# A vision-transformer block on one core: the RMS sum of the FFN by squares and one f32 column instead of Gram matrices, and DMA transposes ahead of the FFN weights

## The chip, the cores and the metric

The kernel runs on one core of a Trainium2 chip. The metric is the device time of one execution in microseconds (us), lower is better. The engines are TensorE (PE in the profile; its weight loads are PEld), VectorE (DVE), ScalarE (ACT), GpSimd (POOL) and the SyncE queue (SP), which issues most DMAs.

## The reference

32 images of 3 x 112 x 112 pixels become 49 patch tokens of 768 pixels each. The rest works on 1568 tokens of width 256. `attn` is a linear-time attention with cumulative sums over the 49 tokens of an image.

```python
h = patches @ W.T + b                                  # 1568 x 256
h = h + attn(layernorm(h))                             # six projections, cumsums, a learned blend, LN, Wo
h = h + ffn(layernorm(h))

def ternary_linear(x, w):                              # w_up: 1024x256, w_down: 256x1024
    alpha = mean(abs(w))
    w_q = sign(w) * (abs(w) > 0.5 * alpha)
    rms = sqrt(sum(x * x, -1)) / sqrt(d)               # d is the width of x
    return (x / (rms + 1e-8)) @ w_q.T

def ffn(x):
    h = gelu(ternary_linear(x, w_up))
    return ternary_linear(h, w_down)                   # its rms is a sum over 1024 hidden values
```

## The kernel before, in words

All five engines run a program of their own, written out by hand as a list of calls at the end of each engine's block (`block.tensor`, `block.vector`, `block.scalar`, `block.gpsimd`, `block.sync`). They meet only at semaphores. The order of the calls is the schedule, and tables name which pair of PSUM banks each result lies in (`P01` to `P67`, in the trace all called `pair`). There are four pairs, so a pair must be read out before the next result takes it.

The tokens are handled in four groups g of eight images, 392 tokens each. From the attention's output on the tokens are cut in wide tiles of 128: three tiles for groups 0 to 2 (384 tokens), three and one of 32 rows for group 3 (416). Most operands are split into a high and a low f16 half (`x_h`, `x_l`), and each product takes two or three f16 matmuls.

The stages of a group:

- Embedding (`embed`, L1496): 6 chunks j of 128 pixels, six matmuls each. Groups 0 and 1 (the first half of the images) get their pixels by transposes on TensorE (`x_transposes`). Groups 2 and 3 get them by six DMA transposes (L429), two for each colour channel c, which overwrite the first half's `x_h` and `x_l`. So each of them waits until groups 0 and 1 have used that channel (`embedded`), and the embeddings of groups 2 and 3 wait for it (`x_flipped`). SP issues its DMAs in order: w_tok, the pixels, the attention weights, w_up (L419), w_down (L421), then the transposes.
- `h_bias` (L1036, half on ScalarE and half on VectorE), `h_to_T`, statistics (`stats_h`), `normalise_h` on ScalarE, `residual`, `x1_to_F`, and its split (`x1_heads`, `x1_rests`). The output bias is added to the residual by `bias_res` on GpSimd or by `biased_h` on VectorE; `BIASED_BY_POOL` says for which groups.
- Ternary weights: `weight_sums` (L692, ScalarE) sums the magnitudes, `weight_means` (L1558) adds them over partitions, `thresholds`, `ternary_below` (L1109) and `ternary` (L1114) round on VectorE, `ternary_to_F` transposes on TensorE and `ternary_copies` stores.
- Attention: projections (L1567), `pos_terms` (L1126), the cumulative sums as scans on VectorE (`scan_pos`, `scan_kv`, both L1175; `count_scan`, L1172), products and sums of them on GpSimd (`pos_products` L526, `pos_sum` L532, `kv_products` L538, `kv_sum`), powers on GpSimd (`pow_gc`, `pow_z`, `pow_h2`), `token_logits` (L1618, f32 matmuls of one column), `pos_to_T` and `kv_to_T` (L1520), `blend` (L1199), `z_to_F` (L1526), `attention_out` (L1658), `second_residual` (L1225), `stats_h2`, `normalise_h2`, `x2_to_F`, `x2_heads` and `x2_rests`.
- FFN: the 1024 hidden values come in four chunks q of 256. `ffn_up(g, q)` (L1674) writes a pair, `ffn_gelus` (L801, ScalarE) applies Gelu in place in PSUM, `hidden_heads` (L808, ScalarE) copies the high half out, and `hidden_rests` (L1250, VectorE) subtracts it for the low half and signals `g_rest`. Only then is the pair free. `ffn_down(g, q)` (L1697) accumulates over q.
- The RMS of the hidden values: `gram(g, chunks)` (L1687) multiplies each hidden tile by itself, 128 x 256 a matmul, high by high and high by low. `square_sums` (L1261, VectorE) takes the diagonal with a mask (`gmask`) and sums it. `pow_ss` on GpSimd, `output_factors` and `outputs` (L1281) follow.

`keep_warm` (L1453) and `fill_gap` (L1458) are matmuls into unused PSUM, where TensorE's list would leave it waiting.

```python
            def hidden_heads(g, q):
                act.wait_ge(gelu_done, NQ * g + q + 1)
                if g > 0:
                    act.wait_ge(down_read, NQ * (g - 1) + q + 1)
                    act.wait_ge(gram_read, NQ * (g - 1) + q + 1)
```

## Time and profile before

| what | value |
|---|---|
| median of 3 runs | 200.01 us (199.88 to 201.25) |
| the profiled execution's own time | 199.59 us |
| its span in the trace | 197.8 us |
| instructions in the trace | 3654 |
| mean granted TensorE clock | 0.995 of full |
| TensorE, VectorE, ScalarE, GpSimd busy | 187.6, 165.3, 126.7, 95.0 us |
| HBM read, written | 9.47 MB, 1.61 MB |

The span is what the trace covers. The profiled execution took 1.8 us more than its span. All rows are from this one execution, with times counted from the start of its span. Busy time of a matmul row includes its pipelined end, so back-to-back matmuls overlap in the rows: their pitch is the difference of their starts.

### The profile page before, as it was taken

How to read it: one execution, taken by the hardware profiler on the slowest of the kernel's cores; microseconds unless marked ns; L12 is line 12 of the kernel's file. 1: busy time of each engine (PE TensorE's matmuls, PEld its weight loads, DVE VectorE, ACT ScalarE, POOL GpSimd, SP SyncE). 2: the span in 40 equal slices, each digit the busy share in tenths (PEclk: the TensorE clock that was granted, in tenths of full speed). 3: DMA queues.
4: the chain of work that ended last, by engine and by line, in shares of the span. 5: the costliest groups of instructions: out<-in, count | busy, mean ns of one | idle time of the engine just before them, and what ended most of it. 6: DMA issues, size and time to landing. Idle time of an engine off the chain costs nothing.

```text
span 197.8 us, 3654 instructions
## 1 busy us (share of the span) xinstructions
PE 187.6 (95%) x1318; PEld 130.3 (66%) x1318; DVE 165.3 (84%) x385; ACT 126.7 (64%) x206; POOL 95.0 (48%) x67
## 2 busy tenths in 40 slices
PE   7799999899998999999999999899999999999991
PEld 2466567566665666665668767579859867875660
DVE  4277989799989999999999999999998879357333
ACT  0585799975486898966889494695177328637200
POOL 4012078174564873995798875990590033010020
PEclk9999999999999999999999999999999999999997
DMA  6999999990000000012221000000002000103002
GB/s 213 293 287 279 283 388 285 219 161 4 3 0 0 0 3 0 0 54 64 81 71 60 3 2 0 0 5 2 0 3 80 0 3 0 53 0 109 0 3 88
DMA packets 17710, 15.33 MB, mean 77 GB/s; under 512 B 10440, under 2 KB 16508, under 8 KB 17692
## 3 DMA queue, kind: packets, MB, share of 16 engines
q1 hardware_dynamic: 17396, 15.03, 28.2%
q8 instruction: 11, 0.18, 0.4%
q10 hardware_dynamic: 296, 0.06, 0.2%
q14 instruction: 7, 0.06, 0.1%
HBM read 9.47 MB, written 1.61 MB: 56 GB/s over the span
## 4 chain that ended last, share of the span: by engine, by line
PE 58%; DVE 18%; DMA 12%; issue 3%; SPq 3%; ACT 2%; POOL 1%; DVEq 0%
PE pair L1567 14%; PE pair L1697 11%; PE pair L1674 7%; DMA dn_f<-in_L_ffn_w_down_dram 6%; PE pair L1496 6%; PE pair L1687 6%; DMA arena<-in_x_dram 6%; DVE arena L1175 4%; DVE st L1050 3%; PE pair L1658 2%; PE pair L1520 2%; PE pair L1526 2%; DVE arena L1126 2%; SPq L417 2%; PE pair L1609 1%
## 5 line engine op out<-in xcount | busy, mean ns | idle before, releaser
L1567 PE MATMUL pair<-x_h,aw_h 128*128 128x392 f16 x88 | 29.3, 333 | 0.1
L1567 PE MATMUL pair<-x_h,aw_l 128*128 128x392 f16 x88 | 29.3, 332 | 0.0
L1567 PE MATMUL pair<-x_l,aw_h 128*128 128x392 f16 x88 | 29.2, 332 | 0.0
L1175 DVE TENSOR_TENSOR_SCAN arena<-inside,arena 128x784 f32<-128x784 f32 x16 | 28.8, 1813 | 0.0
L1496 PE MATMUL pair<-x_h,tokw_hl 128*128 128x392 f16 x96 | 25.2, 329 | 0.0
L1697 PE MATMUL pair<-dnT,arena 128*128 128x256 f16 (+1 forms) x208 | 24.9, 273 | 0.0
L801 ACT ACTIVATE pair<-pair 128x768 f32<-128x768 f32 (+1 forms) x16 | 13.0, 814 | 17.1 <-PE pair L1674 17.1
L1697 PEld LDWEIGHTS pair<-dnT,arena 128*128 128x128 f16 (+1 forms) x208 | 19.7, 98 | 4.0 <-issue 1.5
L1674 PE MATMUL pair<-x_h,upT 128*128 128x384 f16 (+1 forms) x64 | 21.1, 330 | 1.0 <-DVE arena L1165 0.9
L1674 PE MATMUL pair<-x_l,upT 128*128 128x384 f16 (+1 forms) x64 | 21.0, 329 | 0.0
L1250 DVE TENSOR_TENSOR arena<-pair,arena 128x768 f16<-128x768 f32 (+1 forms) x16 | 15.3, 968 | 4.5 <-ACT arena L808 4.4
L526 POOL TENSOR_TENSOR arena<-arena,table 128x784 f32<-128x784 f32 x8 | 14.9, 1864 | 6.9 <-DVE arena L1175 6.9
L1496 PE MATMUL pair<-x_l,tokw_hl 128*128 128x392 f16 x48 | 15.8, 329 | 0.0
L563 POOL TENSOR_TENSOR sr<-ss,p_half 128x3 f32<-128x3 f32 (+1 forms) x4 | 3.6, 890 | 22.6 <-DVE ss L1261 22.6
L555 POOL TENSOR_TENSOR zrs<-zve,p_minus_half 128x3 f32<-128x3 f32 (+1 forms) x4 | 4.2, 1043 | 20.4 <-DVE zve L1213 20.4
L1496 PEld LDWEIGHTS pair<-x_h,tokw_hl 128*128 128x128 f16 x96 | 9.5, 98 | 6.0
L808 ACT ACTIVATE arena<-pair 128x768 f16<-128x768 f32 (+1 forms) x16 | 13.0, 822 | 0.4
L1567 PEld LDWEIGHTS pair<-x_h,aw_l 128*128 128x128 f16 x88 | 8.6, 98 | 6.3
L1567 PEld LDWEIGHTS pair<-x_h,aw_h 128*128 128x128 f16 x88 | 8.6, 98 | 5.7 <-DVE x_h L1217 0.2
L1687 PE MATMUL pair<-arena 128*128 128x256 f16 (+1 forms) x104 | 12.3, 267 | 0.0
L1567 PEld LDWEIGHTS pair<-x_l,aw_h 128*128 128x128 f16 x88 | 8.6, 98 | 5.6 <-issue 0.2
L1687 PEld LDWEIGHTS pair<-arena 128*128 128x128 f16 (+1 forms) x104 | 9.3, 98 | 2.4 <-issue 1.1
(209 smaller groups left out, 463.9 us busy)
## 6 DMA issues: line engine op xcount, KB each, us to landing
arena<-in_x_dram SPq DMA_DIRECT2D x6, 784.0 KB, 7.7
up_f<-in_L_ffn_w_up_dram SPq DMA_DIRECT2D x1, 1024.0 KB, 10.3
dn_f<-in_L_ffn_w_down_dram SPq DMA_DIRECT2D x1, 1024.0 KB, 12.5
out_dram<-aw_f SPq DMA_DIRECT2D x4, 256.0 KB, 2.1
tokw_f<-in_L_tok_W_dram SPq DMA_DIRECT2D x1, 768.0 KB, 4.5
aw_f<-in_L_attn_Wg_dram SPq DMA_DIRECT2D x1, 512.0 KB, 8.0
out_dram<-aw_f SPq DMA_DIRECT2D x4, 128.0 KB, 2.7
aw_f<-in_L_attn_Wpv_dram SPq DMA_DIRECT2D x1, 256.0 KB, 7.6
```

Of the source, the lines that this page charges most:

```text
L526: nc.gpsimd.tensor_tensor(halves(m), halves(m), tab, ALU.mult).then_inc(pos_multiplied, 1)
L555: nc.gpsimd.tensor_tensor(zrs[:, g, 0:NTW[g]], zve[:, g, 0:NTW[g]], p_minus_half[:, 0:NTW[g]], ALU.pow).then_inc(zrs_done, 1)
L801: nc.scalar.activation(u, u, ACT.Gelu).then_inc(gelu_done, 1)
L808: nc.scalar.activation(ghl[:, 2 * q:2 * q + 2, 0, 0:TW[g]], UP_AT[g][q][:, :, 0:TW[g]], ACT.Copy).then_inc(g_head, 1)
L1050: ins = nc.vector.bn_stats(st[0:rows(t), t, :], src[0:rows(t), t * D:(t + 1) * D])
L1175: nc.vector.tensor_tensor_scan(m, inside[:, :], u, 0.0, ALU.mult, ALU.add).then_inc(done, 1)
L1250: nc.vector.tensor_tensor(ghl[:, 2 * q:2 * q + 2, 1, 0:TW[g]], UP_AT[g][q][:, :, 0:TW[g]], ghl[:, 2 * q:2 * q + 2, 0, 0:TW[g]], ALU.subtra ...
L1496: ins = mm(EMBED_AT[g][:, m, 0:TG].rearrange("p (w r) -> p w r", w=SIDE), w[:, j * D + m * 128:j * D + (m + 1) * 128], v[:, j, :].rearrang ...
L1567: ins = mm(images(o), w[:, at:at + 128], v, start=(n == 0), stop=(n == total - 1))
L1674: ins = mm(UP_AT[g][q][:, f % 2, 0:TW[g]], upT[:, k, f * 128:(f + 1) * 128], v[:, k, :], start=(i == 0), stop=(i == 2 * DH - 1))
L1687: ins = mm(o, v[:, 0, :], v, start=(f == 0 and t % 2 == 0), stop=(f == FC - 1 and t in (1, 2)))
L1697: ins = mm(wide(DOWN_AT[g])[0:n, t, :], ghl[:, f, a, t * 128:t * 128 + n], dnT[:, f, :], start=(f == 0 and a == 0 and t % 2 == 0), stop=(f ...
```

## The change

- SP issues the six DMA transposes ahead of w_up and w_down.
- The Gram matrices, their mask and `square_sums`' diagonal go. `hidden_squares(g, q)` on ScalarE writes the squares of the Gelu output, f32, to SBUF. `square_adds(g, q)` on GpSimd adds the four chunks into `sq_sum` (which lies over `up_t` and `dn_t`, the rounded weights, once they are transposed). `square_totals(g)` on TensorE multiplies each 128 x 128 tile of the sum by a column of 1/1024 in f32, 6 matmuls (8 for group 3). `square_sums(g)` is now a copy of three or four columns out of PSUM.
- `bias_res` now adds the output bias on GpSimd for groups 0 and 1.
- All the bank tables and the order of the calls on the four compute engines are written anew, with other numbers of `keep_warm` (26 to 25) and `fill_gap` (19 to 28) matmuls.

```diff
-            sp.dma_start(up_f[:, :].rearrange("p (f d) -> p f d", f=FC),
-                         w_up.rearrange("(f p) d -> p f d", p=128)).then_inc(up_loaded, 16)
-            sp.dma_start(dn_f[:, :].rearrange("p (h f) -> p h f", h=DH),
-                         w_down.rearrange("(h p) f -> p h f", p=128)).then_inc(dn_loaded, 16)
             for c in range(C):
                 for piece, ready, count, dst in ((0, x_sorted[c], 2, x_h), (1, x_split[c], 1, x_l)):
...
+            sp.dma_start(up_f[:, :].rearrange("p (f d) -> p f d", f=FC),
+                         w_up.rearrange("(f p) d -> p f d", p=128)).then_inc(up_loaded, 16)
+            sp.dma_start(dn_f[:, :].rearrange("p (h f) -> p h f", h=DH),
+                         w_down.rearrange("(h p) f -> p h f", p=128)).then_inc(dn_loaded, 16)
...
+        sq_sum = [a[:, :].bitcast(F32)[:, 0:DH * TW[-1]].rearrange("p (h t) -> p h t", h=DH) for a in (up_t, dn_t)]
...
+            def square_adds(g, q):
+                pool.wait_ge(squared, NQ * g + q + 1)
+                if q > 1:
+                    pool.wait_ge(sq_added, 3 * g + q - 1)
+                s = sq_sum[g % 2][:, :, 0:TW[g]]
+                nc.gpsimd.tensor_tensor(s, s, (kvg, hF_all[0], kvg)[q - 1][:, :, 0:TW[g]], ALU.add).then_inc(sq_added, 1)
...
+            def hidden_squares(g, q):
+                act.wait_ge(gelu_done, NQ * g + q + 1)
+                if q == 0 and g > 1:
+                    act.wait_ge(totals_in_psum, g - 1)
+                elif q == 0:
+                    act.wait_ge(ternT_in_psum, 4)
+                elif q == 3:
+                    act.wait_ge(sq_added, 3 * g + 1)
+                elif g > 0:
+                    act.wait_ge(sq_added, 3 * g - (q - 1))
+                o = (sq_sum[g % 2], kvg, hF_all[0], kvg)[q]
+                nc.scalar.activation(o[:, :, 0:TW[g]], UP_AT[g][q][:, :, 0:TW[g]], ACT.Square).then_inc(squared, 1)
...
             def square_sums(g):
-                dve.wait_ge(gram_read, NQ * (g + 1))
...
-                for t in range(NTW[g]):
-                    n = rows(t)
-                    gram = GRAM_AT[g][0:n, t // 2, t % 2 * 256:t % 2 * 256 + 2 * n].rearrange("p (a t) -> p a t", a=2)
-                    ins = nc.vector.tensor_tensor_reduce(
-                        out=junk[0:n, :, 0:n], in0=gram, in1=gmask[0:n, :, 0:n], scale=1.0, scalar=0.0, op0=ALU.mult,
-                        op1=ALU.add, accum_out=ss[0:n, g, t:t + 1])
...
+                dve.wait_ge(totals_in_psum, g + 1)
+                n = min(NTW[g], NW)
+                ins = nc.vector.tensor_copy(ss[:, g, 0:n], GRAM_AT[g][:, 0:n])
...
-            def gram(g, chunks):
-                pe.wait_ge(g_rest, NQ * g + chunks[-1] + 1)
-                for q in chunks:
-                    for t in wide_order(g, q):
...
-                        for f in (2 * q, 2 * q + 1):
-                            v = ghl[:, f, :, t * 128:t * 128 + n]
-                            ins = mm(o, v[:, 0, :], v, start=(f == 0 and t % 2 == 0), stop=(f == FC - 1 and t in (1, 2)))
-                    ins.then_inc(gram_read, 1)
+            def square_totals(g):
+                pe.wait_ge(sq_added, 3 * (g + 1))
+                for t in ((0, 1, 2) if NTW[g] == NW else (0, 1, 3, 2)):
+                    for k in range(DH):
+                        ins = mm(GRAM_AT[g][0:rows(t), t:t + 1], sq_sum[g % 2][:, k, t * 128:t * 128 + rows(t)], mean_col[:, :],
+                                 start=(t == 0 and k == 0), stop=(t == NW - 1 and k == DH - 1))
+                ins.then_inc(totals_in_psum, 1)
```

GpSimd's list in the second half of the program, where the additions come in:

```diff
+            square_adds(0, 1)
+            kv_products(3, 0)
+            square_adds(0, 2)
             pow_gc(3)
+            square_adds(0, 3)
             pow_z(2)
...
             kv_products(3, 1)
             kv_sum(3)
+            square_adds(1, 1)
             pow_h2(2)
+            pow_ss(0)
+            square_adds(1, 2)
+            square_adds(1, 3)
             pow_z(3)
```

The order of VectorE's work around the rounding of the FFN weights, before (L1109 and L1114 are comparison and rounding, L1075 `residual`, L1070 `biased_h`, L1079 `x1_rests`, L1126 `pos_terms`, L1175 a scan, L1036 `h_bias`):

```order
L1109 TENSOR_SCALAR tokw_f<-up_f,thr 128x2048
L1075 TENSOR_TENSOR res<-pair,ring_T 98x1024
L1070 TENSOR_TENSOR pair<-pair,bias_T 98x1024
L1114 SCALAR_TENSOR_TENSOR up_t<-up_f,thr,tokw_f 128x2048
L1079 TENSOR_TENSOR x_l<-pair,x_h 128x16x49
L1075 TENSOR_TENSOR res<-pair,ring_T 98x1024
L1109 TENSOR_SCALAR tokw_f<-dn_f,thr 128x2048
L1114 SCALAR_TENSOR_TENSOR dn_t<-dn_f,thr,tokw_f 128x2048
L1126 SCALAR_TENSOR_TENSOR arena<-pair,vec_s,table 128x392 x4
L1175 SCALAR_TENSOR_TENSOR arena<-inside,arena 128x784
L1036 TENSOR_SCALAR hF<-pair,vec 128x7x56
L1079 TENSOR_TENSOR x_l<-pair,x_h 128x16x49
```

The same place now (L1086 is `h_bias`, L1149 to L1151 `thresholds`, L1159 and L1164 comparison and rounding, L1176 `pos_terms`, L1222 `count_scan`):

```order
L1086 TENSOR_SCALAR hF<-pair,vec 128x7x56 x2
L1149 TENSOR_REDUCE thr_sum<-pair 128x1
L1150 TENSOR_SCALAR thr<-thr_sum 128x1
L1151 TENSOR_SCALAR thr<-thr_sum 128x1
L1159 TENSOR_SCALAR tokw_f<-up_f,thr 128x2048
L1149 TENSOR_REDUCE thr_sum<-pair 128x1
L1150 TENSOR_SCALAR thr<-thr_sum 128x1
L1151 TENSOR_SCALAR thr<-thr_sum 128x1
L1164 SCALAR_TENSOR_TENSOR up_t<-up_f,thr,tokw_f 128x2048
L1159 TENSOR_SCALAR tokw_f<-dn_f,thr 128x2048
L1176 SCALAR_TENSOR_TENSOR arena<-pair,vec_s,table 128x392 x4
L1164 SCALAR_TENSOR_TENSOR dn_t<-dn_f,thr,tokw_f 128x2048
```

Both `h_bias` of groups 2 and 3 moved ahead of the comparisons and the rounding, and the first scan moved behind them.

VectorE where it makes the first low halves of hidden chunks (L1250, `hidden_rests`), before. L1165 are key products, L1050 to L1234 the statistics of the second residual:

```order
L1050 BN_STATS st<-dn_f 128x6 x3
L1053 BN_AGGR hmv<-st 128x2 x3
L1233 TENSOR_REDUCE hk<-hmv 128x3
L1234 TENSOR_REDUCE hmv<-hk 128x3
L1165 TENSOR_TENSOR arena<-pair,key_s 128x784
L1250 TENSOR_TENSOR arena<-pair,arena 128x2x384
L1191 TENSOR_REDUCE kvw<-expo 128x3
L1250 TENSOR_TENSOR arena<-pair,arena 128x2x384 x2
L1239 TENSOR_REDUCE hd<-hsq 128x3
L1240 RECIPROCAL hmv<-hd 128x3
L1241 TENSOR_REDUCE hnb<-hmv 128x3
```

And now (L1300 is `hidden_rests`, L1249 `blend`, L1225 the scan `scan_kv(3, 0)`):

```order
L1215 TENSOR_TENSOR arena<-pair,key_c 128x784
L1249 SCALAR_TENSOR_TENSOR up_f<-pair,kvw,up_f 128x256 x3
L1215 TENSOR_TENSOR arena<-pair,key_s 128x784
L1222 SCALAR_TENSOR_TENSOR x_l<-inside,x_l 128x392
L1225 SCALAR_TENSOR_TENSOR arena<-inside,arena 128x784
L1300 TENSOR_TENSOR arena<-pair,arena 128x2x384 x2
L1289 TENSOR_REDUCE hd<-hsq 128x3
L1290 RECIPROCAL hmv<-hd 128x3
L1291 TENSOR_REDUCE hnb<-hmv 128x3
```

The first `hidden_rests` moved behind `blend(2)`, a count scan and the first big scan of group 3's keys.

TensorE's list in front of the first `ffn_down` (L1697), before (L1674 is `ffn_up`, L1520 `pos_to_T` and `kv_to_T`, L1526 `z_to_F`, L1687 `gram`):

```order
L1674 MATMUL pair<-x_l,upT 128x384
L1520 MATMUL pair<-ident,arena 128x128 x6
L1520 MATMUL pair<-ident,arena 32x128 x2
L1697 MATMUL pair<-dnT,arena 128x256 x12
L1520 MATMUL pair<-ident,x_h 128x128 x6
L1697 MATMUL pair<-dnT,arena 128x256 x24
L1526 MATMUL pair<-ident,up_f 128x128 x6
L1687 MATMUL pair<-arena 128x256 x24
L1526 MATMUL pair<-ident,tokw_hl 128x128 x6
```

And now (L1716 is `ffn_up`, L1568 `z_to_F` and then `x2_to_F`, L1660 and L1663 `token_logits`, L1736 `ffn_down`):

```order
L1716 MATMUL pair<-x_l,upT 128x384
L1568 MATMUL pair<-ident,up_f 128x128 x6
L1660 MATMUL pair<-wdiff,x_l 128x1 x3
L1660 MATMUL pair<-wdiff,x_l 32x1
L1663 MATMUL pair<-ident,x_l 128x1 x3
L1663 MATMUL pair<-ident,x_l 32x1
L1716 MATMUL pair<-x_h,upT 128x384
```

`z_to_F(2)` and `token_logits(3)` now stand between the third and the fourth `ffn_up` of group 0. In the program the wait for the first `hidden_rests` stands between these two.

## Rows read from the trace of the kernel before

**Rows 1.** Page, part 1: busy us, share of the span, instructions
```profile
PE 187.6 (95%) x1318; PEld 130.3 (66%) x1318; DVE 165.3 (84%) x385; ACT 126.7 (64%) x206; POOL 95.0 (48%) x67
```

**Rows 2.** Stretches: length, busy us of PE, PEld, DVE, ACT, POOL, clock, DMA share, GB/s
```profile
57.65:129.63 71.98, 70.01 (x459) 46.83 (x458) 70.23 (x140) 54.74 (x91) 54.84 (x30) 1.00 0.08 23
...
128.90:193.60 64.70, 64.53 (x514) 49.16 (x514) 47.30 (x128) 32.41 (x49) 18.05 (x14) 1.00 0.06 20
```

**Rows 3.** Chain that ended last, in order of time: start us, us, what
```profile
21.03 12.46 DMA dn_f<-in_L_ffn_w_down_dram
...
36.57 4.00 PE pair L1496 x24
...
127.97 0.89 DVE arena L1165
...
136.50 2.62 PE pair L1687 x24
...
187.69 5.88 PE pair L1697 x48
```

**Rows 4.** Timeline of the SP queue, 0 to 62 us: start us, us, what
```profile
25.68 4.77 SPq L429 DMA_TRANSPOSE x_h<-arena  x1
...
39.80 2.00 SPq L429 DMA_TRANSPOSE x_l<-arena  x1
```

**Rows 5.** Timeline of PE, 0 to 62 us
```profile
29.09 1.04 PE L1507 MATMUL pair<-ident,hF 128*98 128x128 f32 x8
...
31.22 1.03 PE L1550 MATMUL pair<-aw_f,lnbb 128*98 128x256 f32 x4
...
33.75 0.28 PE L1558 MATMUL pair<-abs_sum,ones 128*128 128x4 f32 x2
...
36.43 0.33 PE L1496 MATMUL pair<-x_h,tokw_hl 128*128 128x392 f16 x1
```

**Rows 6.** Timeline of DVE, 0 to 131 us
```profile
41.01 2.93 DVE L1114 SCALAR_TENSOR_TENSOR up_t<-up_f,thr,tokw_f 128x2048 f16<-128x2048 f32 x1
...
45.88 1.27 DVE L1109 TENSOR_SCALAR tokw_f<-dn_f,thr 128x2048 f16<-128x2048 f32 x1
...
47.19 2.35 DVE L1114 SCALAR_TENSOR_TENSOR dn_t<-dn_f,thr,tokw_f 128x2048 f16<-128x2048 f32 x1
...
49.45 2.22 DVE L1126 SCALAR_TENSOR_TENSOR arena<-pair,vec_s,table 128x392 f32<-128x392 f32 x4
...
56.74 0.91 DVE L1036 TENSOR_SCALAR hF<-pair,vec 128x392 f32<-128x392 f32 x1
...
128.77 0.95 DVE L1250 TENSOR_TENSOR arena<-pair,arena 128x768 f16<-128x768 f32 x1
```

**Rows 7.** Groups by shape: xcount | busy us, mean ns of one | idle before
```profile
L1175 DVE TENSOR_TENSOR_SCAN arena<-inside,arena 128x784 f32<-128x784 f32 x16 | 28.8, 1813 | 0.0
...
L801 ACT ACTIVATE pair<-pair 128x768 f32<-128x768 f32 x12 | 9.6, 800 | 12.8 <-PE pair L1674 12.8
...
L532 POOL TENSOR_TENSOR arena<-arena 128x784 f32<-128x784 f32 x4 | 7.5, 1863 | 0.4 <-ACT arena L813 0.3
...
L1261 DVE CUSTOM_DVE_ANT_0 junk<-pair,gmask 128x256 f32<-128x256 f32 x12 | 5.1, 424 | 3.4 <-PE pair L1687 3.2
...
L1199 DVE SCALAR_TENSOR_TENSOR up_f<-pair,kvw,up_f 128x256 f32<-128x256 f32 x12 | 5.1, 476 | 0.3 <-PE pair L1520 0.3
```

**Rows 8.** Token logits on PE: timeline rows, and the line's weight loads
```profile
83.55 0.83 PE L1618 MATMUL pair<-wdiff,x_l 128*128 128x1 f32 x6
...
84.31 0.34 PE L1621 MATMUL pair<-ident,x_l 1*128 1x1 f32 x3
...
L1618 PEld LDWEIGHTS pair<-wdiff,x_l x26: 106/192/192, 68.4 to 122.8; 128*128 128x128 f32 x24, 128*32 128x32 f32 x2
```

**Rows 9.** Timeline of POOL and DVE, 92 to 100 us
```profile
95.01 3.11 POOL L538 TENSOR_TENSOR arena<-arena,key_s 128x784 f32<-128x784 f32 x1 [3.41 <-DVE arena L1175]
...
91.31 5.30 DVE L1175 TENSOR_TENSOR_SCAN arena<-inside,arena 128x784 f32<-128x784 f32 x3
```

More of the change, by code:

```diff
@@ L109, in vit_block_program @@
         dnT = sb("dnT", [128, FC, D], F16)
-        hF = [sb(f"hF{i}", [128, DH, TG]) for i in range(2)]
+        hF_all = [sb(f"hF{i}", [128, DH, TW[-1]]) for i in range(2)]
+        hF = [a[:, :, 0:TG] for a in hF_all]
         ring_T = [sb(f"ring_T{i}", [TT, NT * D]) for i in range(2)]
@@ L1302, in _ @@
             h_bias(1)
-            table_copy()
+            output_bias()
             stats_h(0)
             stats_h(1)
-            output_bias()
             h_offsets(0)
+            h_offsets(1)
+            residual(0)
+            residual(1)
+            x1_rests(0)
+            h_bias(2)
+            h_bias(3)
             thresholds(0)
-            h_offsets(1)
+            ternary_below(0)
             thresholds(1)
-            ternary_below(0)
-            residual(0)
-            biased_h(1)
@@ L1314, in _ @@
             ternary(0)
-            x1_rests(0)
-            residual(1)
             ternary_below(1)
+            pos_terms(0)
             ternary(1)
-            pos_terms(0)
+            count_scan(0)
             scan_pos(0, 0)
-            h_bias(2)
+            scan_pos(0, 1)
+            logits(0)
+            stats_h(2)
             x1_rests(1)
-            scan_pos(0, 1)
-            h_bias(3)
-            stats_h(2)
+            gated_values(0)
+            denominators(0)
+            stats_h(3)
@@ L1326, in _ @@
+            shifted_key_terms(0, 0)
+            h_offsets(2)
+            shifted_key_terms(0, 1)
+            blend_weights(0)
+            scan_kv(0, 0)
+            h_offsets(3)
+            scan_kv(0, 1)
+            biased_h(2)
             pos_terms(1)
-            h_offsets(2)
+            biased_h(3)
+            residual(2)
             scan_pos(1, 0)
-            count_scan(0)
-            stats_h(3)
+            count_scan(1)
+            residual(3)
+            x1_rests(2)
             scan_pos(1, 1)
-            biased_h(2)
@@ L1363, in _ @@
             gated_values(2)
-            z_rests(0)
+            logits(2)
             shifted_key_terms(2, 0)
-            pos_terms(3)
-            shifted_key_terms(2, 1)
-            logits(2)
-            scan_kv(2, 0)
             second_residual(0)
@@ L1386, in _ @@
-            logits(3)
-            stats_h2(1)
-            shifted_key_terms(3, 1)
-            hidden_rests(0, 0)
-            blend_weights(2)
-            hidden_rests(0, 1)
-            hidden_rests(0, 2)
-            h2_factors(1)
+            z_variances(1)
+            h2_factors(0)
+            blend_weights(2)
+            scan_pos(3, 1)
+            gated_values(3)
+            second_residual(1)
+            x2_rests(0)
+            stats_h2(1)
+            shifted_key_terms(3, 0)
+            blend(2)
@@ L1394, in _ @@
+            shifted_key_terms(3, 1)
+            count_scan(3)
+            scan_kv(3, 0)
+            hidden_rests(0, 0)
+            hidden_rests(0, 1)
+            h2_factors(1)
+            logits(3)
+            hidden_rests(0, 2)
+            z_rests(2)
+            denominators(2)
+            scan_kv(3, 1)
+            x2_rests(1)
             hidden_rests(0, 3)
-            blend(2)
-            scan_kv(3, 0)
             stats_z(2)
-            z_rests(2)
-            scan_kv(3, 1)
+            denominators(3)
@@ L1400, in _ @@
+            blend_weights(3)
             z_variances(2)
-            x2_rests(1)
+            second_residual(2)
+            hidden_rests(1, 0)
+            stats_h2(2)
             square_sums(0)
-            second_residual(2)
-            stats_h2(2)
+            hidden_rests(1, 1)
+            blend(3)
+            h2_factors(2)
+            hidden_rests(1, 2)
             output_factors(0)
-            hidden_rests(1, 0)
+            stats_z(3)
+            z_rests(3)
             outputs(0, 0)
@@ L1408, in _ @@
             outputs(0, 1)
[L1409 to L1413 removed]
+            z_variances(3)
             hidden_rests(1, 3)
[L1415 to L1417 removed]
             x2_rests(2)
[L1419 to L1420 removed]
             second_residual(3)
```

572 lines of the change are left out of this document (279 added, 293 removed).

## The prediction

> **What bounds the kernel now.** I read the busy shares first [rows 1]: TensorE is at work for 95% of the span and VectorE for 84%. That invites the conclusion that a microsecond taken off TensorE is a microsecond won. The table by stretches corrects it [rows 2]. From 57.65 to 129.63 us both engines have nearly no idle time (1.97 us on TensorE, 1.75 on VectorE), and from 128.9 to 193.6 only TensorE is full: 64.53 of 64.70 us, against 47.30 on VectorE, 32.41 on ScalarE and 18.05 on GpSimd. The chain that ended last says the same [rows 3]: it starts with the load of w_down (landing 33.49), goes to TensorE's embeddings at 36.57, and enters the FFN stage behind a VectorE product that starts at 127.97 and takes 0.89. So there are two questions. When does VectorE have the first low half of a hidden chunk ready (hidden_rests(0,0), which ends near 129.63 [rows 6])? And how much work does TensorE have left from there to its last matmul, which ends at 193.57 [rows 3]?
>
> **The front: transposes ahead of the FFN weights.** TensorE starts the second-half embeddings at 36.43 [rows 5], held by the threshold matmul, which waits for w_down. In the changed order nothing of the FFN weights stands ahead of them, only the bias matmuls (31.22 to 33.75, 2.5 us) and the sixteen hF transposes (1.04 us for eight, their tails overlapping: some 1.9) behind the last first-half embedding at 29.1 [rows 5]. Start: 33.5, so 2.9 us earlier. This needs the flipped pixels. Six transposes were issued from 25.68 to 41.80, the first in 4.77 us while the FFN weights still filled the queue, the last in 2.00 [rows 4]. Issued at about 24, with 2 us each and 2 to land, the last channel is there near 39 and first read near 42. w_up and w_down then go out near 37 and, 1 MB each, land near 42 and 46. Their sums over magnitudes on ScalarE are wanted from about 43 on, so they are hidden, with under 1 us to spare.
> Twelve embeddings of 1.0 us (24 matmuls in 4.00 [rows 3]) and one set of x1 transposes (0.7) end at 46.2 (estimate).
>
> **What this costs on VectorE.** Before, VectorE used the time from 37 to 55 for ternary rounding, because the weights were there. Now it waits: with no weights and no embeddings it has only residuals to do, and the rounding stands behind h_bias(2) and h_bias(3), which need the embeddings' end. h_bias(3) ends at 46.2 + 0.9 = 47.1. Then come some 0.6 of threshold instructions, two comparisons of 1.27, the roundings (2.93 and 2.35), pos_terms(0) 2.22 [rows 6], a count scan of about 0.9 (half the length of a big one), and two big scans at a pitch of 1.75 (1.81 with its overlap [rows 7]): 47.1 + 15.0 = 62.1. Before, the same set was done at 57.65 (56.74 + 0.91 [rows 6]), with the first x1 remainder of group 1 in place of the count scan, both near 0.9, and with one bias addition that GpSimd now takes over. Lag 4.5 us.
> On the way to hidden_rests(0,0) VectorE wins back what it idled before: 1.75 us in the window [rows 2], of which I count 1.0 as waits on others and the rest as gaps between dependent instructions, which stay. In the new order blend(2) (about 1.3 [rows 7]) and a scan of 1.75 stand ahead of it, and the last logits (0.35) behind. The roundings may be 0.6 shorter, since the 2.93 one ran beside a GpSimd subtraction and the 2.35 one only half. 129.63 + 4.5 - 1.0 + 3.05 - 0.35 - 0.6 = 135.2.
>
> **What TensorE has left from there.** Before, 63.35 us from the first transposes behind that wait (130.22) to 193.57. The changes to that list:
> Removed, the Gram matrices: 24 matmuls in 2.62 us for each of three groups [rows 3], and for group 3 the same with eight 32-row ones (some 3.7), 11.5 us in all.
> Added, the columns: 26 f32 matmuls. The nearest row is the token logit, an f32 matmul of one column: three instructions show as six records, from 83.55 to the next at 84.31, 0.25 us per instruction [rows 8]: 6.6 us. Bounds: 0.22 each (5.7 us) if a record went at the Gram matmuls' pitch of 0.109 [rows 3], and 0.38 each (9.9 us) if the two weight loads of 0.19 [rows 8] never overlap a matmul. I take 6.6, by the row that is the same instruction.
> Moved: ffn_up(0,3) 1.3 and token_logits(3) 1.0 now come behind the wait, kv_to_T(2) and z_to_F(2) (0.66 each) ahead of it. Three filler matmuls add 0.8, and a wait of 0.4 for the Gram sums goes.
> 63.35 - 11.5 + 6.6 + 2.3 - 1.3 + 0.8 - 0.4 = 59.8. Last matmul: 135.2 + 59.8 = 195.0, against 193.57. The tail behind it is the same four outputs and stores, so the span is 1.4 us longer.
>
> Here the Trainium skill speaks against the change: its page "FP8 and Floating Point Precision", section "TensorE Precision Notes", gives a true f32 matmul four passes through the array. The trace shows two records per instruction [rows 8], and the sum uses their measured pitch. Four passes at that pitch would make the columns 13.2 us and undo the saving.
>
> **Edits priced at nothing.** VectorE loses thirteen Gram reductions of 0.42 and their reads, 6.4 us, all in the FFN stage where it had 17 us to spare: cover for the lag, no gain by itself. ScalarE gets 16 squares. The Gelu of the same tile takes 0.80 [rows 7]: 13.1 us on top of 32.4 in a stage of 60 us. Each square stands between a Gelu and the high half that frees the pair of banks, so a pair is held 0.8 to 1.6 us longer. TensorE has other work there. I followed the twelve waits behind hidden chunks through the new order and found each met, several with less than 1 us. GpSimd gets twelve additions. The same operation on 784 columns takes 1.86 [rows 7]: 22.5 us on top of 18 in the stage. pow_z(3) now queues behind square_adds(1,3), and attention's second residual waits for it, so one late addition reaches ffn_up(3,0). If that cover fails it costs 1 us per late addition. In the tail the last addition ends under 1 us before its column matmuls, and copy, power and reciprocal hide under ffn_down(3,3) (2.0 us). Without that cover the end moves by up to 2. Whether an addition is stretched, the trace bounds from above: a GpSimd product of that size took 3.11 beside VectorE's scans [rows 9].
> The Trainium skill ("SBUF — State Buffer", section "Who interferes with whom") says that a VectorE instruction with two SBUF inputs blocks a GpSimd one that reads SBUF. The trace agrees: those scans read two SBUF tiles [rows 9]. By that rule the hidden remainders, one of whose inputs is in PSUM, leave the additions alone. With it they cost 1.9, without it up to 3.1.
>
> **Profile and median.** The profiled execution took 199.59 us (span 197.8, 1.8 around it), and the median is 200.01. I forecast 201.0 for a profiled one and 201.2 for the median.
>
> **The rivals.**
> Faster: TensorE's saving counts, because the lag on VectorE is smaller than the queue says. For it: TensorE is at 95% [rows 1]. Against it: the window to 129.63, in which VectorE has under 2 us of slack [rows 2]. If the first hidden remainder comes only 1 us later than before, the time is 200.0 - (63.35 - 59.8) + 1 = 197.5; if it comes earlier than before by half of the front's 2.9 us, 195.
> Slower: a GpSimd addition in the FFN stage takes 3.1 instead of 1.9. The place is square_adds(1,2) and (1,3) ahead of pow_z(3), and the last three ahead of square_totals(3). Price: 1.2 for each of two on the way to ffn_up(3,0) and 1.2 in the tail, 3 us with the slack taken off: 204. It decides from about 2.6 us per addition on. For it: 3.11 in [rows 9]. Against it: in the new order only two scans are left at that point, and both are over (near 141) before the second group's additions begin.
> Late pixels: the first two transposes take up to 4.8 each again [rows 4], since attention weights are still in the queue at 24. Then the flips of channel 0 land near 35, each later one is 1 to 2 us short, and the FFN weights come 2 us later behind them. That shifts VectorE's 47.1 by 1.5 to 2: 203.
>
> **How the numbers follow.** Forecast 0.45, faster rival 0.25, slower 0.17, late pixels 0.13. The measurement can tell about 1% from no change: below 198.0 or above 202.0. The faster rival lies there nearly whole, and the forecast's own range (199 to 203) reaches above 202 with a fifth of its chance. So faster 0.26, same 0.43, slower 0.31. The range takes in 197.5 of the first rival and 204 of the second.
>
> **What would show it.** In the changed profile: the first second-half embedding near 33.5; VectorE idle by about 4 us between 37 and 47; first rounding near 49, first big scan near 58.7; TensorE waiting 2 to 3 us for VectorE's first hidden remainder, which ends near 135; column matmuls at 0.25 each; no wait over 1 us afterwards; last matmul near 195. It is wrong if that remainder ends before 132, if TensorE waits again and again after it, or if the additions take much over 2 us.

## The result and the profile after

The changed kernel took 202.58 us (median of 4 executions, 202.01 to 203.07) against 199.94 us for the kernel before on the same chip: a ratio of 1.0152, 95% interval 1.0114 to 1.0189. It is slower by 1.5%. The profiled execution took 202.01 us (span 200.2). All ratios leave out executions over 1.5% above the fastest of their kernel, two each in e2_weights_first and e9_own_buffer, while the medians given are over all four.

Busy time on the page of the changed kernel, against [rows 1]: 1.9 us less on TensorE, 5.6 less on VectorE, 12 more on ScalarE, 27 more on GpSimd.

```profile
PE 185.7 (93%) x1283; PEld 128.9 (64%) x1283; DVE 159.7 (80%) x364; ACT 138.6 (69%) x222; POOL 122.4 (61%) x78
```

The front, in the timeline of the SP queue (start us, us, what). The transposes go out from 23.91 to 37.14 and the FFN weights behind them, against 25.68 to 41.80 in [rows 4].

```profile
23.91 3.12 SPq L428 DMA_TRANSPOSE x_h<-arena  x1
...
35.15 1.99 SPq L428 DMA_TRANSPOSE x_l<-arena  x1
37.19 1.06 SPq L430 DMA_DIRECT2D up_f<-in_L_ffn_w_up_dram  x1
```

The first second-half embedding, in TensorE's timeline: 3.4 us earlier than in [rows 5].

```profile
33.05 0.33 PE L1538 MATMUL pair<-x_h,tokw_hl 128*128 128x392 f16 x1
```

VectorE's timeline. The last bias, held by the embeddings; the rounding of w_up, which stood at 41.01 in [rows 6]; the first two big scans; the first two hidden remainders.

```profile
45.87 0.93 DVE L1086 TENSOR_SCALAR hF<-pair,vec 128x392 f32<-128x392 f32 x1 [1.05 <-PE pair L1538]
...
49.19 2.34 DVE L1164 SCALAR_TENSOR_TENSOR up_t<-up_f,thr,tokw_f 128x2048 f16<-128x2048 f32 x1
...
58.23 3.45 DVE L1225 TENSOR_TENSOR_SCAN arena<-inside,arena 128x784 f32<-128x784 f32 x2
...
134.39 1.79 DVE L1300 TENSOR_TENSOR arena<-pair,arena 128x768 f16<-128x768 f32 x2
```

So TensorE gains 3.4 us with the embeddings, and VectorE starts its scans 6.6 us later (58.23 against 51.59 in the timeline before). It has done the whole set of work up to the second scan at 61.68, against 57.65 before, which is 4.0 us later; the other 1.6 us of the 5.6 at the first hidden remainder arise between there and 135.34. The stretches (us from:to, length, busy us of PE, PEld, DVE, ACT, POOL, granted clock, DMA share, GB/s) answer to [rows 2].

```profile
57.65:135.34 77.69, 70.47 (x483) 48.42 (x480) 76.18 (x145) 56.94 (x92) 63.24 (x31) 1.00 0.08 22
135.34:195.96 60.62, 60.54 (x468) 46.32 (x468) 39.79 (x105) 40.90 (x61) 38.06 (x24) 0.97 0.06 20
136.60:138.00 1.40, 1.40 (x7) 0.72 (x6) 1.36 (x6) 1.31 (x3) 1.40 (x2) 0.50 0.00 0
138.00:139.40 1.40, 1.40 (x7) 0.67 (x5) 1.40 (x3) 0.31 (x2) 1.40 (x1) 0.50 0.02 6
139.40:141.00 1.60, 1.60 (x14) 1.33 (x13) 1.60 (x1) 1.60 (x3) 1.60 (x2) 0.81 0.00 0
37.00:47.00 10.00, 9.81 (x65) 6.04 (x63) 5.65 (x10) 8.37 (x21) 7.04 (x5) 1.00 0.80 250
```

VectorE is idle for 4.35 of the 10 us from 37 to 47. Behind 135.34 TensorE is full again, but its clock falls: from 136.6 to 140.0 the granted clock is 0.50, the lower of its two levels (1.2 of 2.4 GHz). A value between 0.50 and 1.00 is the mean of a stretch that holds both levels: the 0.81 is 0.50 up to 140.0 and 1.00 from there. TensorE's timeline shows what was ahead of that: a wait of 2.16 us for the hidden remainder, then the token logits, 1.3 us of matmuls one column wide. The first ffn_up matmuls behind them take 0.50 instead of 0.33.

```profile
132.40 0.82 PE L1568 MATMUL pair<-ident,up_f 128*128 128x128 f32 x6
135.38 0.98 PE L1660 MATMUL pair<-wdiff,x_l 128*128 128x1 f32 x8 [2.16 <-DVE arena L1300]
136.29 0.36 PE L1663 MATMUL pair<-ident,x_l 1*128 1x1 f32 x4
136.59 0.50 PE L1716 MATMUL pair<-x_h,upT 128*128 128x384 f16 x1
...
150.89 1.40 PE L1725 MATMUL pair<-mean_col,up_t 128*128 128x1 f32 x12
152.15 0.32 PE L1716 MATMUL pair<-x_h,upT 128*128 128x384 f16 x1
...
192.27 1.70 PE L1725 MATMUL pair<-mean_col,dn_t 128*128 128x1 f32 x16
193.83 2.12 PE L1736 MATMUL pair<-dnT,arena 128*128 128x256 f16 x16
```

The last matmul ends at 195.96, against 193.57 [rows 3]; the 4.2 us of tail behind it are as before. From start to start, six columns take 1.26 us (150.89 to 152.15) and the last eight 1.56: 5.3 us for all 26.

### The profile page after: what moved, and what is told of

Its sections match the earlier page's. It is cut to its first block, busy times and chain, and to the rows that moved or that the text cites. A ratio compares the mean times of both kernels' runs of the same rounds, so it can differ in the third digit from the quotient of the medians.

```text
span 200.2 us, 3617 instructions
## 1 busy us (share of the span) xinstructions
PE 185.7 (93%) x1283; PEld 128.9 (64%) x1283; DVE 159.7 (80%) x364; ACT 138.6 (69%) x222; POOL 122.4 (61%) x78
## 4 chain that ended last, share of the span: by engine, by line
PE 57%; DVE 20%; SPq 6%; ACT 4%; issue 4%; DMA 3%; ACTq 2%; DVEq 0%
PE pair L1609 14%; PE pair L1736 12%; PE pair L1716 10%; SPq L428 6%; DVE arena L1225 5%; PE pair L1538 4%; PE pair L1700 3%; DMA up_f<-in_L_ffn_w_up_dram 3%; PE pair L1725 3%; PE pair L1523 2%; PE pair L1568 2%; DVE arena L1176 2%; PE pair L1562 2%; DVE st L1100 1%; DVE st L1092 1%
## 5 line engine op out<-in xcount | busy, mean ns | idle before, releaser
L1225 DVE TENSOR_TENSOR_SCAN arena<-inside,arena 128x784 f32<-128x784 f32 x16 | 29.4, 1854 | 0.0
L527 POOL TENSOR_TENSOR arena<-arena,table 128x784 f32<-128x784 f32 x8 | 17.2, 2148 | 19.3 <-DVE arena L1225 19.3
L1736 PE MATMUL pair<-dnT,arena 128*128 128x256 f16 (+1 forms) x208 | 25.8, 276 | 0.0
L1736 PEld LDWEIGHTS pair<-dnT,arena 128*128 128x128 f16 (+1 forms) x208 | 20.0, 100 | 5.0 <-issue 2.0
L1716 PE MATMUL pair<-x_h,upT 128*128 128x384 f16 (+1 forms) x64 | 21.9, 342 | 0.9 <-DVE up_f L1249 0.9
L1716 PE MATMUL pair<-x_l,upT 128*128 128x384 f16 (+1 forms) x64 | 21.8, 342 | 0.0
L822 ACT ACTIVATE pair<-pair 128x768 f32<-128x768 f32 (+1 forms) x16 | 13.0, 810 | 11.5 <-PE pair L1716 11.5
L1300 DVE TENSOR_TENSOR arena<-pair,arena 128x768 f16<-128x768 f32 (+1 forms) x16 | 15.4, 968 | 6.2 <-ACT arena L841 6.2
L841 ACT ACTIVATE arena<-pair 128x768 f16<-128x768 f32 (+1 forms) x16 | 13.2, 824 | 0.0
L539 POOL TENSOR_TENSOR arena<-arena,key_s 128x784 f32<-128x784 f32 x4 | 9.6, 2408 | 3.7 <-DVE arena L1225 3.7
L567 POOL TENSOR_TENSOR up_t<-up_t,kvg 128x768 f32<-128x768 f32 x4 | 8.7, 2185 | 3.8 <-ACT kvg L835 3.8
L567 POOL TENSOR_TENSOR dn_t<-dn_t,kvg 128x768 f32<-128x768 f32 (+1 forms) x4 | 7.5, 1876 | 5.8 <-ACT kvg L835 5.8
L689 ACT ACTIVATE ring_T<-pair,nmr,nr 98x256 f32<-98x256 f32 x16 | 7.8, 576 | 4.5 <-DVE nmr L1115 4.5
```

The costliest lines, as they stand in the source:

```text
L527: nc.gpsimd.tensor_tensor(halves(m), halves(m), tab, ALU.mult).then_inc(pos_multiplied, 1)
L539: nc.gpsimd.tensor_tensor(halves(m), halves(m), key[g % 2][:, :, :, 1:PADL], ALU.mult).then_inc(kv_multiplied, 1)
L567: nc.gpsimd.tensor_tensor(s, s, (kvg, hF_all[0], kvg)[q - 1][:, :, 0:TW[g]], ALU.add).then_inc(sq_added, 1)
L822: nc.scalar.activation(u, u, ACT.Gelu).then_inc(gelu_done, 1)
L841: nc.scalar.activation(ghl[:, 2 * q:2 * q + 2, 0, 0:TW[g]], UP_AT[g][q][:, :, 0:TW[g]], ACT.Copy).then_inc(g_head, 1)
L1225: nc.vector.tensor_tensor_scan(m, inside[:, :], u, 0.0, ALU.mult, ALU.add).then_inc(done, 1)
```

## The experiments

Each ran 4 times beside the kernel before on the same chip. Ratios are to that kernel; the change's own is 1.0152 (1.0114 to 1.0189). In this section "the stretch" is the time from the key/value transposes of the third group (126.73 in the change) to the end of the last matmul, 69.2 us in the change. It leaves out the front, where the first big scan starts anywhere from 57.84 to 59.72 us in the profiles that share the change's front, which hides small effects in the medians.

**e1_sums_alone**: the squares, additions and column totals in the old order.

```diff
 # kernel before; squares, additions, column totals and copies as in the change
+            hidden_squares(0, 0)      # ahead of every hidden_heads
             hidden_heads(0, 0)
...
-            gram(0, range(NQ))
+            square_totals(0)          # so for groups 0 to 2
-            gram(3, (1,))
+            square_totals(3)          # ahead of ffn_down(3, 3)
```

> The kernel before, in its own order and with the FFN weights ahead of the transposes, but with the square sums of the change (squares ahead of each hidden_heads, adds, column totals where the Gram products stood). Theory A (the change loses by its new order of instructions, not by its method): TensorE drops 11.5 us of Gram products and gains 5.3 us of columns, less what the empty places cost while it waits for z and x2 remainders (up to 2.5 us): 195 to 197.5 us against 199.9, so 1.5 to 2.5% faster. Theory B (the method itself costs it, squares on ScalarE ahead of the hidden heads and the chain square, add, total holding TensorE): 200 us or more, with waits of TensorE over 1 us at the totals released by GpSimd.

Measured: 206.04 us, ratio 1.0325 (1.0267 to 1.0383). Theory B. Two stretches of its profile, the columns as above, and two of TensorE's waits (us in total, times, longest):

```profile
129.00:140.00 11.00, 8.06 (x66) 6.60 (x64) 6.25 (x12) 8.51 (x16) 9.44 (x5) 0.97 0.01 2
140.00:150.00 10.00, 9.49 (x57) 7.84 (x58) 8.14 (x23) 1.44 (x3) 5.37 (x5) 0.69 0.00 0
```

```profile
PE pair L1568 <- DVE up_f L1248: 2.2, 1, 2.2
...
PE pair L1726 <- POOL up_t L567: 1.3, 1, 1.3
```

TensorE, with 0.12 us idle from 129 to 150 before, now idles 3.45 us there and runs the next 10 us at a clock of 0.69. One row of ScalarE's timeline begins the first wait: the fourth square shares a buffer with the second and waits for its addition; behind it stand the fourth head, its remainder and the blend.

```profile
134.91 0.81 ACT L834 ACTIVATE kvg<-pair 128x768 f32<-128x768 f32 x1 [2.28 <-POOL up_t L567]
```

**e9_own_buffer**: that chain cut.

```diff
-                o = (sq_sum[g % 2], kvg, hF_all[0], kvg)[q]
+                o = (sq_sum[g % 2], kvg, hF_all[0], hF_all[1])[q]
...
             z_to_F(2)
-            square_totals(0)
+            ffn_down(0, 3)
             x2_to_F(1)
             attention_out(2)
-            ffn_down(0, 3)
+            square_totals(0)
```

> e1_sums_alone (old order, new square sums) with two edits: the fourth quarter's squares get a buffer of their own, so that ScalarE doesn't wait for an addition (2.28 us at 132.6 us there, which held the fourth hidden head, the blend of the third group and then TensorE for 2.2 us), and the first group's totals stand behind the output projection of the third group. Theory A (e1_sums_alone lost mostly by this one chain and by the clock of 0.69 from 140 to 150 us behind it): 2.2 + 1.3 us of waits and 3 us of clock go, 199 to 201 us. Theory B (TensorE lacks the Gram products as cover everywhere, and waits come back at the next value): 203 to 206 us, over 5 us of waits behind 129 us still.

Measured: 206.69 us, from 203.19 to 209.01, ratio 1.0253 (1.0150 to 1.0356). Times the 199.28 us of the kernel before beside it that is 202.3 to 206.4 us, above theory A's 199 to 201. The profiled execution took 207.56 us, so its waits need not be those of the fastest. In it the 2.2 us for the blend went and 2.1 for the z remainder came:

```profile
PE pair L1568 <- DVE x_h L1266: 2.1, 1, 2.1
PE pair L1737 <- DVE arena L1299: 1.5, 3, 0.8
PE pair L1726 <- POOL up_t L567: 1.3, 1, 1.3
```

8.6 us of waits stand behind 129 us. Theory B, by the time and by this one profile.

**e12_no_gram**: what the Gram products are worth in the old order.

```diff
-            gram(0, range(NQ))
+            pe.wait_ge(g_rest, 4)
...
-                    ins = nc.vector.tensor_tensor_reduce(
+                nc.vector.tensor_copy(ss[:, g, 0:NTW[g]], ones[:, 0:NTW[g]]).then_inc(ss_done, 1)
```

> The kernel before in its own order, with all 104 Gram products and the reductions on VectorE left out and nothing in their place (no squares, additions or totals): the RMS factors come from a constant, so the output is scaled wrongly by design of the probe. It asks what the products were worth in that order. Theory A (they cover TensorE's waits for the z and x2 remainders, so the old order can't give their time back): 4 us or more of the 11.5 come back as waits behind 129 us, or as a lower clock, and it ends 3 to 7.5 us below the kernel before, 192.5 to 197 us. Theory B (the squares on ScalarE and the additions are all of what e1_sums_alone and e9_own_buffer lost): nearly all is saved, TensorE waits under 2 us in all behind 129 us, 188.5 to 190.5 us.

Measured: 196.55 us against 199.76, ratio 0.9840 (0.9783 to 0.9896). Theory A: with 11.5 us of matmuls gone and nothing in their place, 3.2 us are saved. TensorE's timeline has three new waits, each where a Gram block stood:

```profile
138.09 0.85 PE L1512 MATMUL pair<-ident,tokw_hl 128*128 128x128 f32 x6 [2.20 <-DVE x_h L1215]
158.04 0.27 PE L1644 MATMUL pair<-aw_h,tokw_hl 128*128 128x256 f16 x1 [2.06 <-issue]
174.68 0.34 PE L1660 MATMUL pair<-x_h,upT 128*128 128x416 f16 x1 [2.06 <-issue]
```

The first is put down to the z remainder. The profile names no releaser for the other two, which come behind z_to_F(3) and x2_to_F(3). VectorE's timeline has the remainder of each, the z remainder (L1215) and the x2 remainder (L1244), ending 0.1 us before TensorE goes on:

```profile
156.91 1.02 DVE L1215 TENSOR_TENSOR x_h<-pair,tokw_hl 128x832 f16<-128x832 f32 x1 [0.63 <-ACT tokw_hl L781]
...
173.56 1.02 DVE L1244 TENSOR_TENSOR x_l<-pair,x_h 128x832 f16<-128x832 f32 x1 [1.54 <-ACT x_h L795]
```

Of the 11.5 us 6.3 are these waits; the clock (a mean of 0.87 from 136 to 140, and of 0.80 from 140 to 146) takes 1.7 more. No square or addition can be blamed here.

**e5_old_front**: the old front with a tail made for the new sums. Down products stand in the empty places, every quarter's squares have a buffer, and the third group's totals come later.

```diff
             x2_to_F(2)
             z_to_F(3)
-            square_totals(1)
+            ffn_down(1, 3)
             attention_out(3)
+            square_totals(1)
```

> The kernel before up to the first FFN matmuls (its order and its FFN weights ahead of the transposes), and behind them the square sums of the change with orders fitted to them: down products moved into the places where TensorE would wait for z and x2 remainders, a buffer of its own for the squares of the fourth quarter so that ScalarE need not wait for an addition, the third group's totals behind two up products. Theory A (the change loses at its front, 5.6 us until the first hidden remainder, and its method gains 6 us on TensorE if ScalarE and GpSimd are kept out of the way): first hidden remainder at 128.8 us, TensorE busy to the end with at most 2 us of waits, last matmul at 188 to 190 us, 194.5 to 197 us. Theory B (the squares ahead of each hidden head delay TensorE in any order that starts this early): waits over 4 us in all, a granted clock under 0.9 somewhere behind 130 us, over 199 us.

Measured: 207.07 us, ratio 1.0343 (1.0304 to 1.0381). My theory A fell, and the three signs of theory B came: TensorE waits 9.8 us in all behind 129 us, its clock is 0.50 from about 147.4 to 150.6 us, and the time is over 199. The cause that theory B names, the squares ahead of each head, is not singled out by them. TensorE's largest waits:

```profile
PE pair L1575 <- ACT tokw_hl L811: 2.2, 2, 1.2
PE pair L1730 <- DVE ss L1306: 1.6, 2, 1.1
PE pair L1575 <- DVE x_h L1267: 1.4, 1, 1.4
```

An order by hand moved the waits to ScalarE's norm step, to the copies of the sums and to the z remainder. This execution was also 2 us late at its first scan (53.61 against 51.59), and its first hidden remainder ended at 131.8 instead of 128.8, so the old front was not quite there either.

**e2_weights_first**: the front of the change undone in the new order.

```diff
+            sp.dma_start(up_f[:, :]...)
+            sp.dma_start(dn_f[:, :]...)
             for c in range(C):
                 for piece, ready, count, dst in ...
-            sp.dma_start(up_f[:, :]...)
-            sp.dma_start(dn_f[:, :]...)
```

> The changed kernel with the two FFN weight transfers issued ahead of the six transposes again, nothing else. Theory A (the front of the change is worth what the embeddings gain): first second-half embedding near 36.4 us instead of 33.1, everything behind it 3 us later, about 205 us against 202.6. Theory B (what the embeddings gain waits for the FFN weights anyway, whose sums end at 48.2): the sums end before 40 us, first big scan not later than 58.2 us, 201.5 to 203 us.

Measured: 206.96 us, from 204.93 to 209.93, ratio 1.0290 (1.0213 to 1.0367), by the ratios 2.8 us above the change. Theory A. The profiled execution is the slowest of the four; its first big scan is 6.4 us later than in the change (64.60), not 3. The row of its first second-half embedding:

```profile
37.28 0.51 PE L1538 MATMUL pair<-x_h,tokw_hl 128*128 128x392 f16 x1 [3.62 <-DMA x_l<-arena]
```

**e10_transposes_first**: the same swap alone, the other way, in the kernel before (its diff is that of e2_weights_first with signs turned).

> The kernel before with the six transposes issued ahead of the two FFN weight transfers, nothing else moved. Theory A (the rounding of the FFN weights on VectorE is what the weights' place in the queue decides): in the old order TensorE's weight means and with them all second-half embeddings wait for weight sums that end near 48 us instead of 33, 212 to 216 us, so the two transfers can't be swapped without the new order. Theory B (the sums are early enough): 200 to 203 us.

Measured: 212.87 us, ratio 1.0691 (1.0619 to 1.0762). Theory A, with the threshold matmul waiting:

```profile
45.42 0.59 PE L1558 MATMUL pair<-abs_sum,ones 128*128 128x4 f32 x2 [11.93 <-ACT up_t L692]
```

Neither order takes the other's queue. What the change's front loses to the old one belongs to order and queue together, and no run here splits it.

**e4_totals_twice** and **e7_wide_fill**: two ways to add the same time.

```diff
-                for t in ((0, 1, 2) if NTW[g] == NW else (0, 1, 3, 2)):
+                for t in 2 * ((0, 1, 2) if NTW[g] == NW else (0, 1, 3, 2)):
```

> The changed kernel with every column total computed twice (26 more matmuls of one column). Theory A (TensorE is the bound to the end, a column costs 0.207 us): +5.3 us, 207.9 us. Rival B (columns run in time that TensorE would else wait, or are paid mostly by latency once for each group): +1 to +2.5 us, 203.5 to 205 us.

```diff
                 pe.wait_ge(sq_added, 3 * (g + 1))
+                for _ in range(5 if NTW[g] == NW else 7):
+                    mm(GRAM_AT[g][:, 128:256], ones[:, :], ones[:, :], start=True, stop=True)
```

> The changed kernel with 5 (last group 7) matmuls of 128 columns of ones in front of each group's column totals: the same added time on TensorE as doubling the totals (5.7 us), but wide. e4_totals_twice cost 10.4 us, with a granted clock of 0.50 behind 2.7 us of one-column matmuls. Theory A (the clock falls because one-column matmuls count for little, though the profile calls TensorE busy): +5.7 us only, clock 1.00 behind the totals, 208 us. Rival B (the second 4.8 us of e4_totals_twice come from holding back the square sums, their buffers or the outputs): about 213 us, as there.

Measured: e4_totals_twice 212.98 us, ratio 1.0678 (1.0619 to 1.0737), 10.4 us above the change and outside both theories of its run. e7_wide_fill 208.15 us, ratio 1.0394 (1.0359 to 1.0430), 5.6 above by the medians and 4.8 by the ratios: theory A of its run. Stretches of e4_totals_twice: the doubled columns of the first group and the half clock behind them, then those of the second group and what came behind, then the half clock behind those of the third and of the last group.

```profile
151.00:153.60 2.60, 2.60 (x26) 2.60 (x26) 1.28 (x7) 1.17 (x2) 2.06 (x2) 1.00 0.00 0
...
154.90:156.60 1.70, 1.70 (x10) 1.50 (x9) 0.00 (x0) 1.49 (x2) 0.56 (x1) 0.50 0.00 0
...
171.30:173.90 2.60, 2.60 (x27) 2.60 (x25) 0.97 (x2) 2.01 (x3) 2.51 (x2) 1.00 0.00 0
173.90:177.30 3.40, 3.40 (x28) 2.74 (x29) 3.02 (x10) 2.59 (x5) 1.71 (x2) 1.00 0.00 0
...
188.90:192.30 3.40, 3.40 (x13) 1.57 (x11) 2.71 (x7) 0.02 (x1) 2.10 (x2) 0.51 0.29 102
...
202.80:206.30 3.50, 3.50 (x17) 1.84 (x17) 0.55 (x4) 0.00 (x0) 1.02 (x1) 0.54 0.00 0
```

The profile counts TensorE as 100% busy in the first, and the clock falls all the same. It does so behind three of the four rows of doubled columns and stays at 1.00 behind the second group's, so one-column matmuls alone do not settle it. Three falls of about 3.4 us at half rate cost 5.1 us; with 5.3 us of added columns that is the 10.4 measured. In e7_wide_fill, behind the first group's columns (154.49):

```profile
150.00:160.00 10.00, 10.00 (x85) 8.57 (x84) 7.46 (x24) 5.62 (x9) 7.57 (x5) 1.00 0.01 2
```

**e3_rests_first**, **e6_logits_too**, **e11_factors_too**: the wait of 2.16 us. Each moves more of VectorE's small steps ahead of scan_kv(3, 0), and e6_logits_too puts h2_factors(1) behind it.

```diff
             count_scan(3)
-            scan_kv(3, 0)
             hidden_rests(0, 0)
             hidden_rests(0, 1)
+            h2_factors(1)             # e11 only
+            logits(3)                 # e6 and e11
+            scan_kv(3, 0)
```

> The changed kernel with the first two hidden remainders ahead of the scan of the last key/value half on VectorE (scan_kv(3, 0)). Theory A (the order on VectorE makes TensorE's wait of 2.16 us at 133.2 us, and the granted clock of 0.50 behind it costs 1.75 us more): the wait shrinks to under 0.7 us, the clock stays over 0.9 from 136 to 141 us, about 199.2 us against 202.6 (-1.7%). Rival B (the wait goes and the clock falls all the same, as it comes from what TensorE did before it): 200.9 us. Rival C (the scan is what the end hangs on, and its 1.8 us come back at the key/value transposes): 202 us or more.

> The changed kernel with the first two hidden remainders and the token logits of the last group (logits(3)) ahead of scan_kv(3, 0) on VectorE; in e3_rests_first the logits stayed behind the scan, and TensorE waited 1.02 us for them at 137.6 us. Theory A (the order on VectorE is what makes the waits): both waits under 0.6 us, clock 1.00 from 134 to 141 us, 2.7 us less than the change from the key/value transposes of the third group to the last matmul (e3_rests_first: 1.9 less), 200 us. Rival B (the scan that is put off comes back elsewhere): as e3_rests_first or slower, 201.8 us or more.

> The changed kernel with the first two hidden remainders, the norm factors of the second group (h2_factors(1)) and the last token logits all ahead of scan_kv(3, 0). e6_logits_too had the factors behind the scan, and TensorE waited 1.4 us for what they feed. Theory A (small steps behind the scan are what make the waits): no wait over 0.6 us behind 133 us but the 0.9 us for the blend, last matmul 2.7 to 3.2 us earlier relative to the key/value transposes than in the change, about 200.3 us. Rival B (the scan itself comes due, at the key/value transposes or the remainders behind it): 201.5 us or more.

Measured: 201.79 us, ratio 1.0118 (1.0060 to 1.0176); 202.04, 1.0104 (1.0058 to 1.0151); 202.66, 1.0146 (1.0077 to 1.0214). None can be told from the change by its ratio, and none reached the time of its theory A (199.2, 200 and 200.3 us); the times of e6_logits_too and e11_factors_too are those of their rival B. By the stretch, in one profiled execution each, they are shorter than the change by 1.8, 1.5 and 0.9 us. The wait shrank to 0.48 in all three, and others came in e3 and e6 (TensorE's waits, the first of e3_rests_first, the second of e6_logits_too):

```profile
PE pair L1736 <- DVE bases L1189: 1.0, 1, 1.0
```

```profile
PE pair L1568 <- ACT tokw_hl L811: 1.4, 1, 1.4
```

In e11_factors_too both are gone, and the clock fell, as in this stretch:

```profile
136.00:138.00 2.00, 2.00 (x9) 1.11 (x8) 2.00 (x2) 1.88 (x4) 0.68 (x1) 0.50 0.02 4
```

while in e3_rests_first it held:

```profile
136.00:138.00 2.00, 1.47 (x8) 0.70 (x8) 1.97 (x4) 1.17 (x2) 0.17 (x1) 1.00 0.00 0
```

Over the executions of one kernel it is no constant: the mean clock was 0.978 to 0.989 in all four of the change, 1.00 in two of four of e3_rests_first, 0.998 in two of four of e6_logits_too (the profiled one shows no fall) and 1.00 in one of four of e11_factors_too. With the shorter wait the fall was rarer in these twelve executions and still came, so my theory A of e11_factors_too failed on the clock. What decides in a single execution stays open. A filler inside the wait wasn't tried, as all four pairs of banks are in use there.

**e8_no_adds**: most squares and all additions left out.

```diff
-            hidden_squares(0, 1)      # so for every q > 0
-            square_adds(0, 1)         # all twelve
...
-                pe.wait_ge(sq_added, 3 * (g + 1))
+                pe.wait_ge(squared, g + 1)
```

> The changed kernel without 12 of its 16 squares and without the 12 additions: the totals sum the squares of the first quarter alone, so the RMS factors are computed from a quarter of the hidden values; everything else stays. Theory A (squares and additions are hidden behind TensorE and VectorE, as the prediction costed them): within 0.5 us of the change, 202.1 to 202.8 us. Rival B (they hold ScalarE and GpSimd when the first hidden heads and remainders are due): 1 to 3 us less, 199.6 to 201.6 us, most of it before 141 us.

Measured: 203.70 us, ratio 1.0177 (1.0127 to 1.0227). That is above the range of theory A, by the ratios 0.5 us over the change and within the noise. There is no gain, the stretch is 69.2 us as in the change, and the wait of 2.2 us stands; rival B is out, and theory A's hiding holds.

## Why the prediction was right or wrong

The forecast was 201.2 us, with 202.58 inside its range. But "no change that can be measured" had the largest chance, 0.43, and the measurement says slower by 1.5%. The mechanism was right, a later start of TensorE's last stretch against a shorter list. The time was 1.4 us too small: 0.8 on the list behind the wait (59.8 against 60.62), 0.1 at the first hidden remainder, and 0.4 between the profiled execution and the median. The chances did not follow from their own terms either: the two slower rivals (0.17 and 0.13) and a fifth of the forecast's 0.45 make 0.39 for "slower", not 0.31.

- *The front.* Forecast 33.5 for the first second-half embedding and a rounding near 49; measured 33.05 and 49.19. The idle 4 us of VectorE came out at 4.35, the end of the two big scans at 61.68 against 62.1. Right.
- *The first hidden remainder.* Forecast 135.2, measured 135.34, with a wait of 2.16 us. Right, with some luck: the scans ended 0.4 us early, and VectorE's way from there took 73.7 instead of 73.1. This is where the change loses, 5.6 us against [rows 6].
- *The columns.* 0.25 us each were taken from the token logits, whose 0.83 us stand for three instructions; in a row of six a column costs 0.205. The term was 6.6 us and measured 5.3, below my lower bound of 5.7. That bound took the pitch of 256-column matmuls for the fastest at which a record can go; 0.102 per record is faster. A page of the Trainium skill ("FP8 and Floating Point Precision", "TensorE Precision Notes") gives four passes for true f32. The 13.2 us that the prediction estimated by this rule are not what the trace shows, 5.3 for all 26.
- *The clock, the term that was missing.* The forecast had the wait of 2 to 3 us and gave it no consequence. It had one: 3.4 us at the half rate, 1.7 us lost. The columns, 1.3 us too dear, made up for most of it, so that the sum came out close is partly luck. The Trainium skill ("TensorE: Matmul & The Clock Gate", "HAM oscillation — how this bites in real kernels") says that waits between bursts of matmuls can set the clock back to half rate. Here it fell behind a wait of 2.16 us and one-column matmuls together, in the profiled execution of e11_factors_too behind one of 0.48.
- *The sum.* With both corrected, 63.35 - 11.5 + 5.3 + 2.3 - 1.3 + 0.8 - 0.4 + 1.7 = 60.25 against 60.62 measured. The last matmul came 1.0 us after the forecast 195.0; the profiled time was 202.01 against 201.0. The median lies 0.6 above the profiled execution where I allowed 0.2.
- *Edits priced at nothing.* Right, by e8_no_adds, in this order alone. In the old order the square ahead of the head was one link of the chain of waits in e1_sums_alone.
- *Additions.* 1.80 to 1.95 us each in the FFN stage (forecast 1.86), but for the first, 3.32, beside a scan with two SBUF inputs. These are two rows of GpSimd's timeline:

```profile
132.75 3.32 POOL L567 TENSOR_TENSOR up_t<-up_t,kvg 128x768 f32<-128x768 f32 x1 [1.26 <-ACT kvg L835]
...
137.70 1.81 POOL L567 TENSOR_TENSOR up_t<-up_t,hF 128x768 f32<-128x768 f32 x1
```

- *No wait over 1 us afterwards.* Right: none over 0.1.
- *The rivals.* The faster one needed a lag under 1 us at the first remainder, and it was 5.6. The slower one needed additions of 3.1 in the last groups; they took 1.81 to 1.95. Late pixels: the first transposes took 3.12 and 2.25 and TensorE didn't wait.

What the prediction didn't ask is why 6 us taken from TensorE, the engine at 95%, leave so little. e12_no_gram answers: in the old order all 11.5 us of Gram products were worth 3.2 (2.1 to 4.3 by the interval), less than the 5.3 that the columns cost, since they filled the time in which z and x2 remainders were on their way. So the sums need a new order, which finds other cover (no wait behind 135.34), but this one starts TensorE's last stretch 5.1 us later (135.34 against 130.22), and the stretch is only 2.7 us shorter (60.62 against 63.35). Whether an order exists that has the old start and no such waits is open; e5_old_front wasn't one. No version here that computes the whole result beat the kernel before.

## What to carry to other kernels

Before pricing work removed from a full engine, ask what that work covers: take it out alone, with nothing in its place, and see how much of its time comes back as waits. A time saved behind the last wait for another engine counts only after what that wait has gained or lost, so follow the first item of the last stretch before adding up its rest. If a change puts a wait of about 2 us, or a row of one-column matmuls, in front of wide ones, give the clock behind it a price and a chance.
